# A fused transformer block on one core: values of two small attentions taken from the stationary side, and a new order of the steps

## The chip, the cores and the metric

The kernel is one program on 1 core of one Trainium2 chip. The metric is the device time of a launch in microseconds (us), lower is better: 2002.59 us before the change, the median of 3 runs (2002.2 to 2004.92). The core has five engines with instruction streams of their own, which meet only at semaphores: TensorE (PE in the rows; its weight loads are PEld), VectorE (DVE), ScalarE (ACT), GpSimd (POOL) and SyncE (SP), which here only issues DMAs.

## The reference

Two layers run over `x` and `ctx`, both (128, 64, 128) in float32, so 8192 tokens in 128 sequences of 64.

```
# layer 0: attention of x on ctx, 16 heads of 64, rotary positions, then residual and layer norm
q, k, v = rope(x @ Wq), rope(ctx @ Wk), ctx @ Wv
x = layernorm(x + softmax(q k^T / 8, masked by m0) v @ Wo) * gamma + beta          # eps 1e-3
# layer 1: 16 heads of 8
h = x + mha(rms(x, n1), rms(x, n1), mask m1, sa_w*)                                # self attention
h = h + mha(rms(h, n2), ctx, mask m2, ca_w*)                                       # cross attention
hn = rms(h, n3)
out = h + shared_ffn(hn) + sum over the 2 best of 8 experts of gate * expert_ffn(hn)  # hidden 512, silu
```

Everything is float32. A sequence attends within its own 64 tokens only.

## The kernel before

512 tokens (four tiles of 128, two sequences each) make a group; there are 16 groups. A main loop takes one group after another. One pass of it (an iteration) works on four groups at once, each in another stage: projections and rotary positions of the group two ahead (stage C), the first attention and layer norm of the next one (Z), the two small attentions of this one (A), and shared feed-forward and routing of the one before (B). Behind the loop comes an expert phase: 136 tiles of rows, fetched from a queue in memory by expert, go through two matmuls each (lines 1268 to 1289), and at last three parts are added up per group.

The order of the steps in an iteration is written out by hand for each engine, in the table `ORDER` (from line 49). A step is a name like `S-2.1`: kind, attention, tile. Attention 0 is the big one (heads of 64), 1 and 2 are the small ones (heads of 8). Each engine runs its list strictly in order and waits at semaphores in it. The kinds that matter here:

- `S-a.t`: scores of a tile. TensorE adds the mask and multiplies (lines 1087, 1098, 1105) into `score`, which is one buffer for all attentions; VectorE takes the row maximum (830) and subtracts it (835); ScalarE takes the exponential (623). TensorE may start the next `S` once VectorE has subtracted.
- `PT`: eight 128x128 transposes of the probabilities (1120) into the two halves of `turn`, and two ScalarE copies to `probT` (635).
- `PV-1.t`, `PV-2.t`: probabilities times values for the small attentions (1148). The stationary operand is a 64 column part of `probT`, and `v1` (18 columns for two heads: 8 values and a one each) streams; the ones give the sum of the row. The result stands tokens by head columns in `turn[:, 0]`. VectorE takes the reciprocal of 16 sums (879) and multiplies 128 columns (885) into `o1`.
- `ON`: TensorE turns `o1` (1172) and ScalarE copies it to `o1T` (699), since the next matmul needs head columns on the partitions.
- `W-1.t`, `W-2.t`: the output matrix (1161) and the residual add on VectorE (866). `W-0.t` is the same for the big attention (1158, 860), with the statistics of the layer norm.
- `QK-n`: projection of 128 rotary columns (1054); VectorE multiplies by cosine (815) and sine (822), SP moves the partner rows by DMA, GpSimd adds them (517). `S-0.0` of the next iteration needs the last of these.
- `SM` sums and inverts the rows of attention 0 (846, 851); `LN` applies the layer norm (871, 873); `LG` is the choice of two experts, some 22 small VectorE instructions (895 to 922), `RK` their places in the queue (929 to 934); `UP`, `DN` shared feed-forward; `V` values of attention 0 (1063); `QV`, `KM` projections and masked keys of the small attentions; `XN`, `RN`, `HX`, `HN` normalised inputs; `LD` turns the loaded inputs.

`QK`, `V`, `QV`, `HN`, `LG`, `UP`, `DN` and `LD` share three PSUM banks in turn (`bank_uses`), `W`, `XN`, `ON` and `RK` the one bank `work`; a bank is free again when the step that reads it is done.

## Time and profile before

| | |
|---|---|
| median of 3 runs | 2002.59 us (2002.2 to 2004.92) |
| the profiled execution | 2007.91 us, its span 2006.2 us |
| mean granted TensorE clock | 0.931 of full |
| busy: PE, PEld, DVE, ACT, POOL | 1777.6, 1260.5, 1478.4, 1196.1, 1013.3 us |
| chain of waits, by engine | PE 55%, DVE 18%, issue 7%, ACT 7%, POOL 7%, DMA 3%, SPq 2% |

The profile is of one execution. Busy time of PE contains matmuls that overlap, so 89% busy is no measure of what it could still take. A step's length is best read from start to start of neighbouring rows in a stretch without gaps. Twelve iterations between 211.2 us and 1393.5 us hold all stages and repeat within 1.7 us; the expert phase runs from about 1690 to 1940 us.

### The profile page before, as it was taken

The page shows a single profiled execution, that of the slowest core. Times are in us where ns is not written, and L with a number is a line of the kernel's source. Part 1 is how long each engine was busy: PE and PEld are TensorE (multiplying, and loading weights), DVE is VectorE, ACT ScalarE, POOL GpSimd, SP SyncE. Part 2 cuts the span into 40 slices and gives each one's busy share as a digit, 9 for nine tenths or more (in the row PEclk, how much of TensorE's full clock was granted, in tenths as well). Part 3 has the DMA queues.
Part 4 walks back from the last instruction along what each step waited for, and adds up shares of the span by engine and source line. Part 5 has one row for each costly group of instructions (what it writes and reads, how often), then busy time and mean ns, then how long its engine had stood idle before and what let it go on. Part 6 is the DMA issues. An engine that isn't in the chain of part 4 may idle for free.

```text
span 2006.2 us, 57126 instructions
## 1 busy us (share of the span) xinstructions
PE 1777.6 (89%) x21732; PEld 1260.5 (63%) x21732; DVE 1478.4 (74%) x2928; ACT 1196.1 (60%) x2609; POOL 1013.3 (51%) x962
## 2 busy tenths in 40 slices
PE   5889999898989898989899989898988767999990
PEld 2546666665656565656566656565656545999990
DVE  4768787877878787979696968787876534777772
ACT  0457666766666666666666666666667552555540
POOL 3445555555554555555554546464644232555554
PEclk7889999999999898989898999898989878999995
DMA  6432222222222222222222222222220202432227
GB/s 169 98 79 50 69 58 73 70 64 67 66 67 65 72 57 72 57 72 57 72 57 71 63 66 68 61 68 61 71 52 10 96 12 60 119 103 72 71 58 252
DMA packets 131818, 147.69 MB, mean 74 GB/s; under 512 B 44496, under 2 KB 101456, under 8 KB 131280
## 3 DMA queue, kind: packets, MB, share of 16 engines
q1 hardware_dynamic: 110736, 115.88, 23.3%
q0 software_dynamic: 8448, 17.45, 2.7%
q10 hardware_dynamic: 12368, 10.71, 1.6%
q8 instruction: 180, 2.95, 0.6%
q14 instruction: 86, 0.70, 0.1%
HBM read 47.89 MB, written 26.89 MB: 37 GB/s over the span
## 4 chain that ended last, share of the span: by engine, by line
PE 55%; DVE 18%; issue 7%; ACT 7%; POOL 7%; DMA 3%; SPq 2%; POOLq 0%; ACTq 0%; DVEq 0%
PE banks L1289 6%; PE turn L1148 6%; PE turn L1120 5%; PE banks L1063 5%; PE banks L1054 5%; PE banks L1105 4%; DVE rowmax L830 4%; DVE prob L835 4%; POOL k L548 4%; PE work L1158 3%; PE banks L1276 3%; PE work L1276 3%; PE banks L1227 3%; PE banks L1087 2%; ACT probT L635 2%
## 5 line engine op out<-in xcount | busy, mean ns | idle before, releaser
L830 DVE TENSOR_REDUCE rowmax<-banks 128x16 f32<-128x1024 f32 x192 | 233.2, 1215 | 163.0 <-PE banks L1098 117.6
L623 ACT ACTIVATE prob<-prob 128x1024 f32<-128x1024 f32 x192 | 203.0, 1058 | 158.4 <-DVE prob L835 158.4
L635 ACT COPY probT<-turn 128x512 f32<-128x512 f32 x384 | 206.8, 589 | 63.8 <-PE turn L1120 62.9
L835 DVE TENSOR_TENSOR prob<-banks,rowmax 128x1024 f32<-128x1024 f32 x192 | 235.0, 1224 | 6.6
L523 POOL TENSOR_TENSOR prob<-prob,rowinv 128x1024 f32<-128x1024 f32 x64 | 121.6, 1899 | 201.4 <-DVE rowinv L851 201.3
L1120 PEld LDWEIGHTS turn<-ident_s,prob 128*128 128x128 f32 x1536 | 178.3, 146 | 71.2 <-ACT prob L623 38.8
L557 POOL DMA_INDIRECT queue<-packed,slot x128 | 128.6, 1005 | 183.2 <-DVE slot L934 151.9
L1120 PE MATMUL turn<-ident_s,prob 128*128 128x128 f32 x1536 | 211.4, 282 | 5.1 <-POOL prob L523 4.6
L616 ACT COPY v<-banks 64x512 f32<-64x512 f32 (+1 forms) x320 | 152.1, 495 | 91.4 <-PE banks L1063 88.3
L573 POOL DMA_INDIRECT parts<-residual,dst x136 | 134.6, 990 | 133.4 <-DVE residual L1003 129.8
L517 POOL TENSOR_TENSOR qk<-qk,part_m 128x512 f32<-128x512 f32 x128 | 161.2, 1275 | 59.2 <-DMA part_m<-part_s 59.0
L1148 PEld LDWEIGHTS turn<-v,probT 128*64 128x64 f32 x4096 | 131.8, 138 | 78.6 <-ACT probT L635 38.9
L822 DVE TENSOR_TENSOR part_s<-banks,sin_s 128x512 f32<-128x512 f32 x256 | 174.0, 680 | 7.1 <-POOL qk L517 6.1
L517 POOL TENSOR_TENSOR wide<-wide,part_m 128x512 f32<-128x512 f32 x128 | 161.7, 1278 | 33.7 <-DMA part_m<-part_s 33.1
L548 POOL TENSOR_SCALAR k<-kp,headmask_s 128x512 f32<-128x512 f32 x96 | 149.0, 1562 | 54.5 <-ACT kp L662 54.4
L1148 PE MATMUL turn<-v,probT 128*64 128x18 f32 x4096 | 143.3, 212 | 16.7 <-ACT probT L635 16.7
L1063 PE MATMUL banks<-wv_s,cT 128*128 128x512 f32 x256 | 151.9, 723 | 3.5 <-DVE part_s L822 3.5
L1054 PE MATMUL banks<-xT,wq_s 128*128 128x512 f32 x256 | 137.5, 637 | 9.2 <-DVE part_s L822 7.1
L1289 PE MATMUL banks<-nT,part_s 128*128 128x128 f32 x1088 | 143.8, 275 | 0.7 <-ACT nT L764 0.7
L1010 DVE SCALAR_TENSOR_TENSOR hid<-hid,banks 128x512 f32<-128x512 f32 x136 | 93.5, 688 | 66.9 <-ACT hid L757 65.6
L533 POOL TENSOR_TENSOR rstd<-meansq,halves 128x1 f32<-128x1 f32 x128 | 71.1, 555 | 141.2 <-ACT square L689 141.1
L1105 PE MATMUL banks<-k,q 64*64 64x512 f32 x1024 | 141.2, 625 | 0.0
(149 smaller groups left out, 3795.9 us busy)
## 6 DMA issues: line engine op xcount, KB each, us to landing
part_m<-part_s SPq DMA_DIRECT2D x512, 128.0 KB, 2.4
prob<-queue SPq DMA_DIRECT2D x136, 65.0 KB, 1.9
k<-parts SPq DMA_DIRECT2D x32, 256.0 KB, 4.1
x_s<-in_x SPq DMA_DIRECT2D x16, 256.0 KB, 3.2
c_s<-in_ctx SPq DMA_DIRECT2D x16, 256.0 KB, 3.4
residual<-in_x SPq DMA_DIRECT2D x16, 256.0 KB, 2.9
m_s<-in_m SPq DMA_DIRECT2D x32, 128.0 KB, 3.0
base<-acc ACTq DMA_DIRECT2D x16, 256.0 KB, 3.6
```

The source lines that it names most:

```text
L517: done(nc.gpsimd.tensor_tensor(into, into, part_m[:, n % 4], ALU.add), "pool_qk")
L548: ins = nc.gpsimd.tensor_scalar(k1[:, :, hh], kp[:].rearrange("p (b s) -> p b s", b=B), headmask_s[:, hh:hh + 1], None, ALU.mult)
L623: done(nc.scalar.activation(pr, pr, ACT.Exp, scale=float((D1 if a else D0) ** -0.5)), stream("act_exp", a))
L635: done(nc.scalar.copy(probT[:, 4 * half:4 * half + 4], turn[:, half, :]), stream("act_pt", a))
L830: link(nc.vector.tensor_reduce(rowmax[:], sc, AX.X, ALU.max), "A" if a else "Z")
L835: done(nc.vector.tensor_tensor(pr, sc, rowmax[:].unsqueeze(2).to_broadcast([P, H, S]), ALU.subtract), stream("dve_sub", a))
L1054: done(nc.tensor.matmul(pj(step, 0), w[:, n % NC0], src, start=True, stop=True), "pe_qk")
L1063: ins = nc.tensor.matmul(pj(step, n), cT[:, iz % 3, t * P:(t + 1) * P], wv_s[:, half * 512:(half + 1) * 512], start=True, stop=True)
L1105: ins = nc.tensor.matmul(score[b * S:(b + 1) * S, hp], q1[rows, ts + b * S:ts + b * S + S], k1[rows, 2 * t + b].rearrange("p h k -> p (h k)"),
L1120: ins = nc.tensor.transpose(turn[:, half, j * P:(j + 1) * P], prob[:, half_of_ring(a, t, g), jj * P:(jj + 1) * P], ident_s[:])
L1148: ins = nc.tensor.matmul(turn[b * S:(b + 1) * S, 0, j * w:(j + 1) * w], probT[:, j, b * S:(b + 1) * S], v1[:, t, b, j].rearrange("p c d -> ...
L1289: ins = nc.tensor.matmul(banks[:, j % 4, c * P:(c + 1) * P], w1b[:, j % 2, c * P:(c + 1) * P], xTe[:, j % 2], start=True, stop=True)
```

## The change

The two small attentions swap the sides of their value product. The stationary operand is now a 32 column part of the values, `probT` streams, and the result comes out with head columns on the partitions, tokens along the row. For this `v1` is padded: each pair of heads has 32 columns, 16 of values and 16 of zeros, and a part for an odd pair starts 16 columns earlier, so that its values land in the upper half of the 32 rows and both pairs add up in the same rows. Four parts cover the 128 rows of PSUM. The row sums come from a second set of matmuls with a table of ones, `head_of`, which writes each head's sum onto all 8 of its rows. So there are 8 matmuls over 128 columns (sums) and 16 over 64 columns (values) per tile, where there were 16 over 18 columns.

VectorE then takes the reciprocal of 128x128 sums and multiplies 128x128 values straight into `o1T`. Step `ON` is gone on TensorE and ScalarE, with its two semaphores; `W` waits for VectorE. To make room, some small tables lie inside other buffers, and part of the routing constants is loaded later, ahead of the expert weights. The lists in `ORDER` are all new.

```diff
     "pe": """
-    XN-1.0 V-0 XN-1.1 HN S-0.0 XN-1.2 LD UP-0 UP-1 XN-1.3 UP-2 UP-3 QV-1 QK-0 QK-1 QK-2 LG PT-0.0 QK-3 DN-0 S-1.0
+    V-0 XN-1.0 XN-1.1 S-0.0 HN XN-1.2 LG XN-1.3 LD QV-1 QK-0 QK-1 QK-2 QK-3 UP-0 RK UP-1 S-1.0 PT-0.0 UP-2 UP-3 QK-4
...
-        v1 = sb("v1", [P, TILES, 2, NC0, 2, D1 + 1])
-        inv1 = sb("inv1", [P, H])
-        o1, o1T = sb("o1", [P, P]), sb("o1T", [P, P])
+        v1 = sb("v1", [P, TILES, 2, NC0, 2, 2 * D1])
+        head_of = sb("head_of", [P, 2, 2, 2 * D1])
+        inv1, o1T = sb("inv1", [P, P]), sb("o1T", [P, P])
...
+            sp.dma_start(late_s, route[:, 8 + 2 * (tokens // P):]).then_inc(s_late, 16)
             sp.dma_start(w1_s, w1[:, HC:].rearrange("p c d -> p (c d)")).then_inc(s_exp, 16)
...
-                    elif kind == "ON":
-                        a, t = step[1:]
-                        after(act, "pe_on", ia, TILES * (a - 1) + t)
-
-                        if t or a > 1:
-                            after(act, "pe_w1", ia, tile(a, t) - 1)
-                        elif not is_zero(ia):
-                            after(act, "pe_w1", ia - 1, 2 * TILES - 1)
-                        done(nc.scalar.copy(o1T[:], work[:, 0:P]), "act_on")
...
                         after(dve, "pe_pv1", ia, TILES * (a - 1) + t)
-                        o = turn[:, 0, 0:H * (D1 + 1)].rearrange("p (h d) -> p h d", h=H)
-                        link(nc.vector.reciprocal(inv1[:], o[:, :, D1]), "A")
+                        link(nc.vector.reciprocal(inv1[:], turn[:, 0, P:2 * P]), "A")
...
-                        done(nc.vector.tensor_tensor(o1[:].rearrange("p (h d) -> p h d", h=H), o[:, :, 0:D1],
-                                                     inv1[:].unsqueeze(2).to_broadcast([P, H, D1]), ALU.mult), "dve_on")
+                        done(nc.vector.tensor_tensor(o1T[:], turn[:, 0, 0:P], inv1[:], ALU.mult), "dve_on")
...
                             after(pe, "act_pt1", ia, 2 * tile(a, t) + 1)
-                            for j in range(NC0):
-                                for b in range(2):
-                                    w = 2 * (D1 + 1)
-                                    ins = nc.tensor.matmul(turn[b * S:(b + 1) * S, 0, j * w:(j + 1) * w],
-                                                           probT[:, j, b * S:(b + 1) * S],
-                                                           v1[:, t, b, j].rearrange("p c d -> p (c d)"), start=True, stop=True)
...
+                            def head_columns(table, odd):
+
+                                return table[:, 2 * D1 * odd:2 * D1 * (odd + 2)]
+
+                            sums = head_of[:].rearrange("p n z d -> p (n z d)")
+                            for odd in range(2):
+                                for k in range(NC0 // 2):
+                                    nc.tensor.matmul(turn[32 * k:32 * k + 32, 0, P:2 * P], head_columns(sums, odd), probT[:, 2 * k + odd],
+                                                     start=not odd, stop=True, skip_group_check=True)
+                            for b in range(2):
+                                for odd in range(2):
+                                    for k in range(NC0 // 2):
+                                        pair = v1[:, t, b, 2 * k:2 * k + 2].rearrange("p n z d -> p (n z d)")
+                                        ins = nc.tensor.matmul(turn[32 * k:32 * k + 32, 0, b * S:(b + 1) * S], head_columns(pair, odd),
+                                                               probT[:, 2 * k + odd, b * S:(b + 1) * S],
+                                                               start=False, stop=True, skip_group_check=True)
                             done(ins, "pe_pv1")
...
-                            after(pe, "act_on", ia, TILES * (a - 1) + t)
+                            after(pe, "dve_on", ia, TILES * (a - 1) + t)
                             ins = nc.tensor.matmul(work[:, 0:P], o1T[:], l1w_s[:, 4 * (a - 1) + 3], start=True, stop=True)
```

TensorE, where one iteration ends and the next begins, before: from `PT-2.3` (1120) on to `S-0.0` (1087, 1098); `work` and `turn` are PSUM banks, `xn` the normalised input that is turned.

```order
L1120 MATMUL turn<-ident_s,prob 128x128 x8
L1161 MATMUL work<-l1w_s,o1T 128x128
L1148 MATMUL turn<-v1,probT 64x18 x16
L1172 MATMUL work<-ident_s,o1 128x128
L1161 MATMUL work<-l1w_s,o1T 128x128
L1167 MATMUL work<-ident_s,xn 128x128
L1063 MATMUL banks<-wv_s,cT 128x512 x2
L1167 MATMUL work<-ident_s,xn 128x128
L1193 MATMUL banks<-ident_s,packed 128x128 x4
L1087 MATMUL banks<-bias,ident_b 64x512 x4
```

The same place after the change:

```order
L1111 MATMUL turn<-ident_s,prob 128x128 x8
L1166 MATMUL work<-l1w_s,o1T 128x128
L1147 MATMUL turn<-probT,head_of 32x128 x8
L1153 MATMUL turn<-probT,v1 32x64 x16
L1166 MATMUL work<-l1w_s,o1T 128x128
L1054 MATMUL banks<-wv_s,cT 128x512 x2
L1172 MATMUL work<-ident_s,xn 128x128 x2
L1078 MATMUL banks<-bias,ident_b 64x512 x4
```

The turn of `o1` is gone, the values of attention 0 (`V-0`) come ahead of the first turn of `xn`, and the turn of `packed` (`HN`) comes behind the scores.

VectorE at the start of an iteration, before: from `S-0.0` on, where `hid` is the shared feed-forward, `rowsum` and `rowinv` are `SM-0`, and `wide` and `part_s` are `QK-0`.

```order
L830 TENSOR_REDUCE rowmax<-banks 128x16
L835 TENSOR_TENSOR prob<-banks,rowmax 128x1024
L940 SCALAR_TENSOR_TENSOR hid<-hid,banks 128x512 x4
L846 TENSOR_REDUCE rowsum<-prob 128x16
L851 RECIPROCAL rowinv<-rowsum 128x16
L815 TENSOR_TENSOR wide<-banks,cos_s 128x512
L822 TENSOR_TENSOR part_s<-banks,sin_s 128x512
```

The same place after the change:

```order
L822 TENSOR_REDUCE rowmax<-banks 128x16
L827 TENSOR_TENSOR prob<-banks,rowmax 128x1024
L885 COPY packed<-packed 128x4x128
L887 COPY lg<-banks 128x32
L890 TENSOR_REDUCE top1<-lg 128x4
L891 TENSOR_TENSOR eq<-lg,top1 128x32
```

The choice of experts (`LG`) now stands right behind the first scores, ahead of the feed-forward, `SM-0` and the first `QK` steps.

VectorE from `S-1.2` to `S-1.3`, before: `h` with `residual` and `stats` is `W-0.0`, `inv1` and `o1` are `PV-1.1`.

```order
L830 TENSOR_REDUCE rowmax<-banks 128x16
L835 TENSOR_TENSOR prob<-banks,rowmax 128x1024
L815 TENSOR_TENSOR wide<-banks,cos_s 128x512
L822 TENSOR_TENSOR part_s<-banks,sin_s 128x512
L860 TENSOR_TENSOR h<-residual,work 128x128
L862 BN_STATS stats<-h 128x6
L863 BN_AGGR moments<-stats 128x2
L864 TENSOR_SCALAR var0<-moments 128x1
L866 TENSOR_TENSOR h<-h,work 128x128
L879 RECIPROCAL inv1<-turn 128x16
L885 TENSOR_TENSOR o1<-turn,inv1 128x128
```

The same place after the change:

```order
L822 TENSOR_REDUCE rowmax<-banks 128x16
L827 TENSOR_TENSOR prob<-banks,rowmax 128x1024
L858 TENSOR_TENSOR h<-h,work 128x128
L870 RECIPROCAL inv1<-turn 128x128
L876 TENSOR_TENSOR o1T<-turn,inv1 128x128
```

The `QK` step and `W-0.0` have left this stretch, and the reciprocal is over 128 columns instead of 16.

## Rows read from the trace of the kernel before

**Rows 1.** Busy by stretch: length, then PE, PEld, DVE, ACT, POOL, clock, DMA, GB/s

```profile
918.80:1017.36 98.56, 92.37 (x1214) 61.93 (x1214) 79.02 (x147) 66.32 (x147) 53.47 (x50) 0.95 0.27 66
991.40:996.40 5.00, 3.80 (x7) 1.73 (x8) 0.99 (x4) 2.98 (x12) 3.20 (x4) 0.55 0.49 146
```

**Rows 2.** Timeline of DVE, score steps S-1.0, S-0.2, S-2.3, S-0.0, S-1.0: start, length, instruction

```profile
918.80 1.22 DVE L830 TENSOR_REDUCE rowmax<-banks 128x16 f32<-128x1024 f32 x1
...
945.22 1.22 DVE L830 TENSOR_REDUCE rowmax<-banks 128x16 f32<-128x1024 f32 x1 [0.44 <-PE banks L1098]
...
982.61 1.22 DVE L830 TENSOR_REDUCE rowmax<-banks 128x16 f32<-128x1024 f32 x1 [0.46 <-PE banks L1105]
...
999.72 1.23 DVE L830 TENSOR_REDUCE rowmax<-banks 128x16 f32<-128x1024 f32 x1 [6.80 <-PE banks L1098]
...
1017.36 1.22 DVE L830 TENSOR_REDUCE rowmax<-banks 128x16 f32<-128x1024 f32 x1
```

**Rows 3.** Timeline of PE, end of one iteration and start of the next

```profile
988.65 1.11 PE L1148 MATMUL turn<-v,probT 128*64 128x18 f32 x32 [0.59 <-ACT probT L635]
990.53 0.30 PE L1172 MATMUL work<-ident_s,o 128*128 128x128 f32 x1 [0.77 <-DVE o L885]
991.28 0.46 PE L1161 MATMUL work<-l1w_s,o1T 128*128 128x128 f32 x2 [0.45 <-ACT o1T L699]
992.94 0.45 PE L1167 MATMUL work<-ident_s,xn 128*128 128x128 f32 x1 [1.20 <-ACT xn L705]
993.18 3.74 PE L1063 MATMUL banks<-wv_s,cT 128*128 128x512 f32 x4
...
997.92 0.64 PE L1087 MATMUL banks<-bias,ident_b 64*64 64x512 bf16 x4
```

**Rows 4.** Timeline of PE, single steps at the full clock

```profile
924.70 1.11 PE L1148 MATMUL turn<-v,probT 128*64 128x18 f32 x32
925.74 0.41 PE L1087 MATMUL banks<-bias,ident_b 64*64 64x512 bf16 x4
...
927.99 1.88 PE L1063 MATMUL banks<-wv_s,cT 128*128 128x512 f32 x4
...
939.74 0.27 PE L1172 MATMUL work<-ident_s,o 128*128 128x128 f32 x1
939.85 1.04 PE L1120 MATMUL turn<-ident_s,prob 128*128 128x128 f32 x8
...
950.01 1.16 PE L1137 MATMUL turn<-probT,v 64*64 64x64 f32 x64 [0.30 <-ACT probT L635]
```

**Rows 5.** Groups of instructions, whole run: busy us, mean ns, idle before

```profile
L885 DVE TENSOR_TENSOR o<-turn,inv 128x128 f32<-128x128 f32 x128 | 37.3, 291 | 4.4
L879 DVE RECIPROCAL inv<-turn 128x16 f32<-128x16 f32 x128 | 31.3, 245 | 26.3 <-PE turn L1148 26.3
L851 DVE RECIPROCAL rowinv<-rowsum 128x16 f32<-128x16 f32 x64 | 16.2, 253 | 2.2
L917 DVE RECIPROCAL g<-den 128x4 f32<-128x4 f32 x16 | 2.9, 178 | 0.6
L1148 PEld LDWEIGHTS turn<-v,probT 128*64 128x64 f32 x4096 | 131.8, 138 | 78.6 <-ACT probT L635 38.9 <-issue 36.1
L699 ACT COPY o1T<-work 128x128 f32<-128x128 f32 x128 | 34.3, 268 | 104.5 <-PE work L1172 104.4
```

**Rows 6.** Timeline of DVE, start of an iteration: QK-0, QK-1, first of LG

```profile
909.44 0.69 DVE L815 TENSOR_TENSOR qk<-banks,cos_s 128x512 f32<-128x512 f32 x1 [0.39 <-PE banks L1054]
...
910.65 0.68 DVE L815 TENSOR_TENSOR qk<-banks,cos_s 128x512 f32<-128x512 f32 x1
...
913.04 0.49 DVE L895 COPY packed<-packed 128x512 f32<-128x512 f32 x1
```

**Rows 7.** Timeline of DVE and of POOL, the last QK steps of an iteration

```profile
988.14 0.68 DVE L822 TENSOR_TENSOR part_s<-banks,sin_s 128x512 f32<-128x512 f32 x1
...
994.26 2.48 POOL L517 TENSOR_TENSOR qk<-qk,part_m 128x512 f32<-128x512 f32 x2 [0.62 <-DMA part_m<-part_s]
```

More of the change, by code:

```diff
@@ L128, in bank_uses @@
             n += 1
[L129 removed]
+        if s[0] in ("W", "XN", "RK"):
             uses[(s, 0)] = "work"
@@ L377, in readers @@
                 return [("act_xn", TILES * (step[1] - 1) + step[2])]
-            if kind == "ON":
-                return [("act_on", TILES * (step[1] - 1) + step[2])]
             if kind == "PT":
@@ L1167, in iteration @@
                         done(nc.tensor.transpose(work[:, 0:P], xn[:, t % 2], ident_s[:]), "pe_xn")
-                    elif kind == "ON":
-                        a, t = step[1:]
-                        free()
-                        after(pe, "dve_on", ia, TILES * (a - 1) + t)
-                        done(nc.tensor.transpose(work[:, 0:P], o1[:], ident_s[:]), "pe_on")
                     elif kind == "QV":
```

101 lines of the change are left out of this document (51 added, 50 removed).

## The prediction, written before the changed kernel ran

> **What bounds the kernel now.** I read the busy time by stretch first. One iteration takes 98.56 us, and in it PE is busy 92 us and DVE 79 us [rows 1]. That names PE, but the busy time of PE holds overlaps. So I went to the timeline and laid step against step. From start to start the PE steps of an iteration add up to 85 us (`QK` 0.86, `V` 1.72, `S` 1.2 to 1.3, `PT` 0.9, `PV` 1.05, `W-0` 1.8, `QV` 2.6, `UP` 0.86, `DN` 3.7 and small ones), and the DVE steps to 79 us (`S` 2.4, `QK` 1.2, `SM` 1.4, `W-0` 0.9, `LN` 1.6 and small ones). Both are well short of 98.6, so neither engine bounds the whole: they hand work to each other through the one score buffer, and the time is lost where one runs dry. DVE shows where. It waits 6.8 us for the first scores of a new iteration [rows 2], and in that place the PE rows have waits of 0.59, 0.77, 0.45 and 1.20 us one behind the other: a chain from the last `PV` through VectorE, the turn of `o1`, the ScalarE copy and `W`, and then a wait for `xn` [rows 3]. Behind these the granted clock is 0.55 over 5 us, between the levels of 1.2 and 2.4 GHz, and `V-0` takes 3.74 us where another tile's takes 1.88 [rows 1, 3, 4]. The reader is to see that PE is short of work here, not of speed. The expert phase is not touched by the change.
>
> I cut an iteration at three DVE rows: from `S-2.3` to the next `S-1.0` 34.75 us, from `S-1.0` to `S-0.2` 26.42 us, from `S-0.2` to `S-2.3` 37.39 us [rows 2]. Together they are 98.56 us.
>
> **The value product on PE.** Before it takes 1.04 us per tile from start to start (924.70 to 925.74) [rows 4]. After there are 24 matmuls, 48 passes, since a float32 matmul shows as two. If the four column parts run side by side, each streams as much as the `PV` of attention 0, which has four parts in flight too, with 64 passes in 1.16 us at most [rows 4]. Bounds: a quarter less than now, as 48 passes stand to 64 in that row (about 0.8 us), and, if nothing runs side by side, some 3.5 us. I take 1.04 us, no change, as the row with four parts is the nearest.
>
> **The turn and its copy.** `ON` costs PE 0.11 us (939.74 to 939.85) [rows 4], 8 times an iteration, about 0.9 us; ScalarE loses 8 copies of 268 ns [rows 5], which nothing waited for except `W`. The real gain is in the chain, below.
>
> **The reciprocal.** This is what speaks against the change. It grows from 16 to 128 columns. Of 4 columns it takes 178 ns and of 16 columns 253 ns [rows 5], so 6.25 ns for each column. A multiply over 128 columns takes 291 ns in all [rows 5], so this is not the usual 1 ns per column. From 245 ns, 112 columns more are 700 ns: 0.95 us. Bounds: 0.29 us, if it ran as the multiply does, and 1.2 us, if the slope were a third steeper than these two points. I take 0.95. A `PV` on DVE, both instructions, goes from 0.49 to 1.19 us; 8 of them add 5.6 us to the 79 us of DVE. PE's load falls to 84 us, DVE's rises to 85: the two are level, and a stall of either is now a stall of both. The multiply also frees `turn` 0.7 us later for the next `PT`.
>
> The Trainium skill (VectorE: DVE Perf Modes, First, the fixed hardware budget) has the reciprocal as an iterated divide with a repeat count of 8; 8 cycles of its 0.96 GHz would be an estimated 8.3 ns per column and 1.2 us in all. The two rows here show 6.25, and I stay with them.
>
> **The end of an iteration, step by step (DVE `S-2.3` = 0).** Scores done at 2.4; exponential 3.5; `PT-2.3` waits for `turn`, which the longer `PV-2.2` frees at 4.0, and is done at 4.9; `W-2.2`; copies; `PV-2.3` 5.8 to 6.8; DVE comes to it after `LN-3` and `W-2.2`, 7.2 to 8.4; `W-2.3` 8.8; `V-0` follows at once, since it waits for none of these, to 10.6; the two turns of `xn` fit behind. But `S-0.0` waits for the last `QK` steps. Before, 6.1 us pass from the sine of `QK-15` to the GpSimd adds, for its DMA, and the two adds take 2.5 us [rows 7]. After, the sine starts at 4.6, so the adds end at 13.2, and DVE starts `S-0.0` at 14.6. Before it was 17.1 (982.61 to 999.72) [rows 2]. So 2.5 us go, and the wait of 6.8 us becomes one of about 5.
>
> **The start of an iteration.** Behind `S-0.0` DVE has now, without a gap I can find: scores 2.4, copy and choice of experts 5.6 (913.04 to 918.80 before, with a small wait) [rows 2, 6], `SM-0` 1.4, four `QK` of 1.2 (909.44 to 910.65) [rows 6], `RK` 0.9, two `UP` 1.2. That is 16.3 us, so `S-1.0` comes at 30.9, against 34.75: 3.9 us less. Four waits for `UP` (1.1 us in all) go with it. `HN` and `LG` on PE come just in time behind the ScalarE copies of `V-0`, and the masked keys are ready 3 us early.
>
> **`S-1.0` to `S-0.2`.** DVE's steps add up to 24.4 us before, with 2.0 us of waits, and to 26.9 us after: plus 2.8 for four `PV`, `UP` twice in, `RK` and `DN` out. The `QK` steps stand so that no stretch between two scores is overfull. I carry 1.1 us of waits: 28.0 us, 1.6 us more than before.
>
> **`S-0.2` to `S-2.3`.** Here PE has the more, 35.5 us against 32.2 before, since `DN` (3.7 us) moved in and four turns went out. DVE has 33. Before, 5 us were lost: a wait of 2 us for DVE ahead of `S-2.2` and a spell at the lower clock behind it. After, following the steps, I find 2.1 us of waits: 37.6 us, 0.2 more.
>
> **Sum.** 30.9 + 28.0 + 37.6 = 96.5 us an iteration, 2.1 less. Thirteen iterations hold all stages and two hold most; I count 14: 29 us. Where the small attentions run alone at the end, 4 or 8 tiles in a row, nothing covers the longer reciprocal, and it takes the place of turn and copy one for one; I add 3 us for that and the longer preparation. Net 26 us: 2007.9 - 26 = 1982 for a profiled execution. The one of before lies 5.3 us above the median of the runs, so by the runs 2002.6 - 26 = 1977 us. The moved constants, the ones table and the padded `v1` cost nothing in the loop: they are written once at the start beside the first loads, and the late load lies ahead of the expert weights, where DMA is nearly idle.
>
> **Rivals.**
> - *DVE becomes the bound, slower.* My walk assumes that the new order lowers DVE's idle time from 19.6 us to about 12. If the first stretch gains nothing, because the clock falls there as before and the turns of `xn` arrive late behind `HX` and `V-0` on ScalarE, an iteration takes 34.7 + 28.0 + 37.6 = 100.3 us: 14 x 1.8 = 25 us more, 2028 us. It decides from 5.6 us: so much idle time has to go to pay for the reciprocals. For it: levels of 84 and 85 us. Against: the 6.8 us wait starts in a chain that is plainly cut [rows 3]. 20%.
> - *The parts don't run side by side.* Then 8 tiles each take 2.5 us more on PE: 14 x 20 = 280 us more, some 2290 us. Against it: in 1.04 us PE did 32 weight loads of 138 ns each [rows 4, 5], which is 4.4 us of loads, in two column halves of all 128 rows; so loads do overlap between column parts. The Trainium skill (TensorE: Matmul & The Clock Gate, Part 3, The mechanism) says that a weight load overlaps running matmuls only when its row group differs; here every part uses all row groups, so by that rule this rival would hold. The rows speak against the rule. 4%.
> - *The reciprocal is cheap,* 0.29 us at 128 columns. DVE then keeps its 79 us, and 5 us more can go per iteration: 1977 - 70 = 1907 us. Against: three rows with one slope [rows 5]. 4%.
> - *It cancels.* The stretches that gain and those that lose come out equal: 1999 to 2006 us. 9%.
>
> **Chances.** The forecast 63%, with its own range of 1958 to 1995 us. Runs of this kernel differ by up to 0.2% (4 us), and less than that is no change. Faster 67%, same 9%, slower 24%. The range reaches up into the first rival and down past the forecast by the uncertainty of 2 us an iteration: 1950 to 2020 us.
>
> **What would show it.** In the changed profile: the value product at 1.0 us from start to start; the reciprocal at 0.95 us; DVE busy 84 to 85 us an iteration; the wait ahead of the first scores at about 5 us; the three stretches at 31, 28 and 38 us. I am wrong if the second stretch takes over 30 us, or if the clock stays low past the first scores of an iteration and the first stretch stays near 34.

## The result, and the profile after

The changed kernel takes **1974.86 us** (median of 4 runs, 1966.45 to 1979.94), and the kernel before, on the same chip, 2003.68 us (median of 4 runs, 2002.2 to 2004.92). The ratio is 0.9852, with a 95% interval of 0.981 to 0.9895: faster by 1.5%, between 1.0 and 1.9%. The forecast was 1977 us. The profiled execution took 1979.94 us, with a span of 1978.1 against 2006.2.

The busy time of the engines, from the page of the kernel after:

```profile
PE 1734.3 (88%) x23652; PEld 1230.1 (62%) x23652; DVE 1495.1 (76%) x2928; ACT 1157.6 (59%) x2417; POOL 1012.9 (51%) x963
```

The chain that ended last is PE for 68% of the span and DVE for 15%, where it was 55 and 18%.

**One iteration.** This is the view of [rows 1] for the kernel after, in an iteration at the full clock, cut at the DVE steps `S-2.3`, `S-0.0`, `S-1.0`, `S-0.2` and `S-2.3` (length, then busy time of PE, PEld, DVE, ACT, POOL, clock, DMA share, GB/s):

```profile
864.65:959.98 95.33, 87.89 (x1332) 58.38 (x1332) 79.46 (x148) 63.84 (x134) 53.42 (x50) 1.00 0.27 68
864.65:879.67 15.02, 10.08 (x195) 7.01 (x196) 8.26 (x19) 9.27 (x28) 8.14 (x10) 1.00 0.33 85
879.67:894.94 15.27, 13.86 (x74) 7.30 (x74) 14.35 (x41) 11.51 (x25) 6.52 (x4) 1.00 0.19 43
894.94:923.73 28.79, 28.22 (x513) 18.50 (x511) 26.88 (x40) 18.68 (x35) 14.41 (x15) 1.00 0.30 72
923.73:959.98 36.25, 35.74 (x556) 25.57 (x555) 29.97 (x51) 24.38 (x49) 24.36 (x22) 1.00 0.27 68
```

The reader is to see three things. The stretch from `S-2.3` to `S-1.0` fell from 34.75 us [rows 2] to 15.02 + 15.27 = 30.29; the second rose from 26.42 to 28.79; the third fell from 37.39 to 36.25. The clock is 1.00 in every stretch, where [rows 1] has 0.95 over the iteration. And DVE is busy 79.46 us, as before (79.02).

This is one of the shortest iterations. Twelve of them, from `S-2.3` to `S-2.3`, have a mean of 96.2 us, against 98.5 before; the three stretches have means of 31.1, 28.9 and 36.2 us, against 34.9, 26.4 and 37.1. From `S-2.3` to `S-0.0` seven take 15.0 to 15.3 us and five 15.7 to 16.1, and in five of the twelve the granted clock there is below full (0.89 to 0.96).

**New instructions.** A value product on PE (first all sums, then the values, then the next step), and the groups of the reciprocal and of its multiply on DVE, whole run:

```profile
904.41 0.65 PE L1147 MATMUL turn<-probT,head_of 128*32 128x128 f32 x16
904.87 0.63 PE L1153 MATMUL turn<-probT,v 128*32 128x64 f32 x32
905.43 0.41 PE L1078 MATMUL banks<-bias,ident_b 64*64 64x512 bf16 x4
```

```profile
L870 DVE RECIPROCAL inv<-turn 128x128 f32<-128x128 f32 x128 | 121.4, 949 | 49.8 <-PE turn L1153 49.4
L876 DVE TENSOR_TENSOR o1T<-turn,inv 128x128 f32<-128x128 f32 x128 | 37.3, 292 | 4.4
```

The product takes 905.43 - 904.41 = 1.02 us (before 1.04, [rows 4]) and the reciprocal 949 ns.

**The end of an iteration** (the place of [rows 3, 7], in the iteration that follows the one above), timeline of the kernel after, PE, POOL and DVE (start, length, instruction, and in brackets the wait ahead of it):

```profile
969.13 0.46 PE L1166 MATMUL work<-l1w_s,o1T 128*128 128x128 f32 x2 [1.49 <-DVE o1T L876]
969.43 1.89 PE L1054 MATMUL banks<-wv_s,cT 128*128 128x512 f32 x4
...
970.43 0.55 POOL L534 TENSOR_TENSOR rstd<-meansq,halves 128x1 f32<-128x1 f32 x1 [2.02 <-ACT square L690]
970.95 2.49 POOL L518 TENSOR_TENSOR qk<-qk,part_m 128x512 f32<-128x512 f32 x2
...
973.58 0.41 PE L1078 MATMUL banks<-bias,ident_b 64*64 64x512 bf16 x4 [1.36 <-POOL qk L518]
...
974.99 1.23 DVE L822 TENSOR_REDUCE rowmax<-banks 128x16 f32<-128x1024 f32 x1 [4.67 <-PE banks L1089]
```

`V-0` takes 1.89 us, where it took 3.74 [rows 3]; the wait ahead of the first scores is 4.67 us, where it was 6.80 [rows 2].

**Where the 28 us are.** The first `S-0.0` of the full iterations comes 8.4 us sooner (202.68 against 211.12). From it to the thirteenth the kernel after takes 1155.3 us (to 1358.01) and the one before 1181.7 (to 1392.83): 12 full iterations give 26.4 us, 2.2 each. From there to the expert phase (first matmul of line 1276 at 1669.2 against 1697.6) the kernel after takes 6.4 us longer. 8.4 + 26.4 - 6.4 = 28.4 us, and the expert phase adds nothing. The 12 iterations are not equal: from 95.1 to 97.8 us, mean 96.3.

### The profile page after: what moved, and what is told of

The parts are those of the page before. It is cut to its first block, busy times and chain, and to the rows that moved or that the text cites. A ratio compares the mean times of both kernels' runs of the same rounds, so it can differ in the third digit from the quotient of the medians.

```text
span 1978.1 us, 60506 instructions
## 1 busy us (share of the span) xinstructions
PE 1734.3 (88%) x23652; PEld 1230.1 (62%) x23652; DVE 1495.1 (76%) x2928; ACT 1157.6 (59%) x2417; POOL 1012.9 (51%) x963
## 4 chain that ended last, share of the span: by engine, by line
PE 68%; DVE 15%; issue 5%; POOL 4%; DMA 3%; ACT 3%; SPq 1%; POOLq 0%; ACTq 0%; DVEq 0%
PE turn L1111 8%; PE banks L1045 8%; PE banks L1289 6%; PE work L1163 6%; DVE inv L870 4%; PE banks L1054 4%; PE turn L1128 3%; PE banks L1089 3%; PE banks L1276 3%; PE work L1276 3%; PE banks L1237 3%; PE banks L1227 3%; PE banks L1096 3%; PE turn L1147 3%; PE turn L1153 2%
## 5 line engine op out<-in xcount | busy, mean ns | idle before, releaser
L1111 PEld LDWEIGHTS turn<-ident_s,prob 128*128 128x128 f32 x1536 | 170.4, 141 | 160.2 <-issue 111.8
L1111 PE MATMUL turn<-ident_s,prob 128*128 128x128 f32 x1536 | 205.9, 277 | 39.8 <-DVE o1T L876 37.9
L827 DVE TENSOR_TENSOR prob<-banks,rowmax 128x1024 f32<-128x1024 f32 x192 | 235.1, 1224 | 6.6
L617 ACT COPY v<-banks 64x512 f32<-64x512 f32 x256 | 147.9, 578 | 48.2 <-PE banks L1054 45.9
L870 DVE RECIPROCAL inv<-turn 128x128 f32<-128x128 f32 x128 | 121.4, 949 | 49.8 <-PE turn L1153 49.4
L1045 PE MATMUL banks<-xT,wq_s 128*128 128x512 f32 x256 | 132.3, 631 | 12.4 <-DVE part_s L814 7.0
L1045 PE MATMUL banks<-cT,wk_s 128*128 128x512 f32 x256 | 132.4, 613 | 5.3 <-DVE part_s L814 3.7
L1289 PEld LDWEIGHTS banks<-nT,part_s 128*128 128x128 f32 x1088 | 134.5, 195 | 0.2 <-issue 0.2
L1096 PE MATMUL banks<-k,q 64*64 64x512 f32 x1024 | 134.4, 599 | 0.0
L1054 PE MATMUL banks<-wv_s,cT 128*128 128x512 f32 x256 | 126.6, 618 | 7.1 <-DVE part_s L814 7.0
```

The costliest lines, as they stand in the source:

```text
L827: done(nc.vector.tensor_tensor(pr, sc, rowmax[:].unsqueeze(2).to_broadcast([P, H, S]), ALU.subtract), stream("dve_sub", a))
L870: link(nc.vector.reciprocal(inv1[:], turn[:, 0, P:2 * P]), "A")
L1045: done(nc.tensor.matmul(pj(step, 0), w[:, n % NC0], src, start=True, stop=True), "pe_qk")
L1054: ins = nc.tensor.matmul(pj(step, n), cT[:, iz % 3, t * P:(t + 1) * P], wv_s[:, half * 512:(half + 1) * 512], start=True, stop=True)
L1096: ins = nc.tensor.matmul(score[b * S:(b + 1) * S, hp], q1[rows, ts + b * S:ts + b * S + S], k1[rows, 2 * t + b].rearrange("p h k -> p (h k)"),
L1111: ins = nc.tensor.transpose(turn[:, half, j * P:(j + 1) * P], prob[:, half_of_ring(a, t, g), jj * P:(jj + 1) * P], ident_s[:])
```

## The experiments

The theory: the gain comes from the change as a whole, the value product without a turn together with an order that fits it, and it is made at the end of an iteration, in the chain from the last `PV` to the first scores (the rows above already give half of it, 2.4 of 4.5 us, to the part behind these scores). Rivals: the order alone carries it; the mathematics alone carry it; or it is an effect of something that neither names.

Every ratio is to the kernel before, run beside the kernel in question. Its median there was 2005.9 to 2009.5 us, where it was 2003.7 beside the kernel after; so a difference of some 6 us or less to the kernel after is not settled by the times.

### The two halves, each alone

**New mathematics, old order.** The lists of the kernel before, without the `ON` entries:

```diff
-    V-0 XN-1.0 XN-1.1 S-0.0 HN XN-1.2 LG XN-1.3 LD QV-1 QK-0 ...
+    XN-1.0 V-0 XN-1.1 HN S-0.0 XN-1.2 LD UP-0 UP-1 XN-1.3 ...
```

> The new value product, reciprocal and missing turn under the order lists of before, with the ON steps struck out. Theory A (the order carries the gain, the new product alone only swaps costs): VectorE gets 5.6 us more an iteration at places chosen for short reciprocals, the turn and its copy give back about as much, so 1995 to 2020 us. Theory B (the missing turn and copy are the gain, and the new lists only tidy up): 1980 to 1988 us.

Measured: 2020.19 us, ratio 1.0066 (1.0041 to 1.0091). Slower than before, at the upper end of theory A.

**Old mathematics, new order.** The lists of the kernel after, with `ON` ahead of the next `PT` or `W`:

```diff
-    ... PV-2.2 W-2.1 PT-2.3 W-2.2 PV-2.3 W-2.3
+    ... PV-2.2 W-2.1 ON-2.2 PT-2.3 W-2.2 PV-2.3 ON-2.3 W-2.3
```

> The kernel before (18 column products, turn of o1, ScalarE copy) under the new order lists, with each ON put in ahead of the next PT or W. Theory A (the order carries the gain): V-0 fills the wait at the start of an iteration and LN and the choice of experts stay clear of GpSimd adds, so 1975 to 1988 us. Theory B (the product carries it): 1998 us or more.

Measured: 2098.51 us, ratio 1.0439 (1.0396 to 1.0482), with iterations of about 104 us: in theory B's open range. This is no fair test of an order: `ON-2.1` takes the one `work` bank, which is only free when DVE has added `W-2.0` to `h`, and that stands behind `S-2.3` on DVE. So it was run again with that one step moved:

```diff
-    ... PV-2.1 S-2.3 W-2.0 PV-2.2 QK-15 ...
+    ... W-2.0 PV-2.1 S-2.3 PV-2.2 QK-15 ...
```

> The kernel before in its mathematics (16-column reciprocal, turn ON of o1 and its copy) with the order of the changed kernel, ON put in ahead of the next PT or W, and in VectorE's list W-2.0 moved ahead of PV-2.1, so that no ON waits for a W behind S-2.3. Theory A: the order alone carries the gain, and the run without W-2.0 moved was slow through that one wait only: 1970 to 1990 us. Theory B: the order is worth something only with the turns gone, as they need the one work bank: 2010 us or more, with waits of 1 us and more ahead of ON.

Measured: 2010.44 us, ratio 1.0029 (1.0014 to 1.0043). Theory B, with its 2010 us. The two halves cost 0.7 and 0.3%, and both together give 1.5%: with these two orders neither is worth anything without the other. The new order was made for the new product; whether a third order would serve the old mathematics, or a third the new, was not tried. The stretches say where the time lies. New mathematics in the old order, an iteration and its part from `S-2.3` to `S-0.0`, columns as above:

```profile
887.60:986.05 98.45, 89.06 (x1332) 58.52 (x1332) 83.84 (x149) 64.24 (x138) 53.50 (x50) 0.98 0.27 64
887.60:904.53 16.93, 12.65 (x201) 8.26 (x201) 9.22 (x20) 9.81 (x27) 8.63 (x11) 0.90 0.39 99
```

The same two rows of the old mathematics in the new order with `W-2.0` moved:

```profile
976.94:1075.93 98.99, 92.30 (x1212) 62.44 (x1212) 74.72 (x147) 66.31 (x142) 53.51 (x50) 0.95 0.27 65
976.94:993.92 16.98, 12.81 (x166) 9.03 (x167) 6.74 (x16) 8.92 (x29) 8.13 (x10) 0.80 0.29 74
```

From there to `S-1.0` they take 18.04 and 17.16 us. So both have 34 to 35 us from `S-2.3` to `S-1.0`, as before; only the pair has 30.3 (means of twelve iterations: 34.9 before, 35.2 and 34.0 in the halves, 31.1 in the pair). The other two stretches take 63.5 and 64.9 us together in these two kernels, 63.8 before and 65.0 after. And the granted clock from `S-2.3` to the first scores is 0.80 with the old mathematics in either order; with the new in the old order 0.90 in this iteration, and 0.81 in the two of 17.65 and 17.68 us that stand before and behind it; in the kernel after 1.00 in seven iterations of twelve. The timeline of PE in that place, old mathematics in the new order:

```profile
982.18 0.33 PE L1172 MATMUL work<-ident_s,o 128*128 128x128 f32 x1 [1.65 <-DVE h L866]
...
984.20 1.90 PE L1148 MATMUL turn<-v,probT 128*64 128x18 f32 x32 [0.59 <-ACT probT L635]
986.87 0.45 PE L1172 MATMUL work<-ident_s,o 128*128 128x128 f32 x1 [0.77 <-DVE o L885]
...
988.33 3.09 PE L1063 MATMUL banks<-wv_s,cT 128*128 128x512 f32 x4
```

After the waits for the turn, `PV-2.3` takes 1.90 us (1.11 at the full clock) and `V-0` 3.09 (1.89). The new order has taken the wait of 1.20 us for `xn` away from ahead of `V-0`; the new mathematics take two of the three hand-overs of `o1` away. With either left, the clock falls there in the iterations read here. These two steps at the lower clock are 2.0 us longer, as much as this part is longer than in the kernel after (16.98 against 15.01). Which wait brings the clock down is not shown: the kernel after has a wait of 1.49 us too, ahead of the last `W`, and `V-0` behind it takes 1.89 us.

The part behind the first scores has another cause in each half. Old mathematics in the new order, PE, and then the row of busy time of the new mathematics in the old order:

```profile
996.16 0.30 PE L1167 MATMUL work<-ident_s,xn 128*128 128x128 f32 x1 [1.72 <-ACT xn L705]
```

```profile
904.53:922.57 18.04, 17.70 (x154) 11.51 (x155) 15.39 (x37) 13.40 (x27) 7.81 (x5) 1.00 0.13 30
```

In the first, PE stands 1.72 us for ScalarE (0.58 in the kernel after), and the clock is 0.90 over the part. In the second the clock is full and PE is busy nearly throughout, since the old order has more TensorE steps here: it is the placing of the work, not the clock.

The DVE column adds up as the prediction's sum, and more: new mathematics +4.8 us an iteration (83.84 against 79.02), new order -4.3 (74.72), both +0.4. The kernel with 74.72 us of DVE is the one with 98.99 us an iteration. DVE's level by itself does not decide here.

### V-0 and the turn of xn

The new order has `V-0` ahead of `XN-1.0`. Put back:

```diff
-    V-0 XN-1.0 XN-1.1 S-0.0 HN ...
+    XN-1.0 V-0 XN-1.1 S-0.0 HN ...
```

> The changed kernel with one swap on TensorE: the first turn of xn ahead of V-0, as it was before. Theory A (V-0 fills a wait that sets the end): TensorE waits about 1 us more for xn in each iteration and the clock falls there, 8 to 20 us more than the changed kernel. Theory B (S-0.0 waits for the GpSimd adds of the last QK steps anyway, 1.36 us in the trace after): under 4 us.

Measured: 1983.96 us, ratio 0.9878 (0.9849 to 0.9907). PE in that place:

```profile
781.05 0.45 PE L1172 MATMUL work<-ident_s,xn 128*128 128x128 f32 x1 [1.20 <-ACT xn L697]
781.29 3.51 PE L1054 MATMUL banks<-wv_s,cT 128*128 128x512 f32 x4
...
877.86 0.30 PE L1172 MATMUL work<-ident_s,xn 128*128 128x128 f32 x1 [1.20 <-ACT xn L697]
878.09 1.96 PE L1054 MATMUL banks<-wv_s,cT 128*128 128x512 f32 x4
```

The wait of 1.20 us is back, and in the first of these two iterations `V-0` behind it takes 3.51 us at a granted clock of 0.55, nearly as in [rows 3]. In the second, with the same wait, `V-0` takes 1.96 us and the clock stays full. So such a wait does not always bring the clock down, and what decides is not shown. The swap costs little: from `S-2.3` to the first scores the mean is 16.2 us against 15.4. PE would have waited 1.36 us for GpSimd's adds here, and now finds them done. The time is 9 us above the kernel after, at the lower end of theory A, but the intervals overlap, so what the order of these two steps is worth is not settled.

### Column parts side by side

The order of the matmuls of one value product, changed so that those of one 32-column part follow each other:

```diff
-  for odd in range(2):
-      for k in range(NC0 // 2):            # sums, from head_of
+  for k in range(NC0 // 2):
+      for odd in range(2):
...
-  for b in range(2):
-      for odd in range(2):
-          for k in range(NC0 // 2):        # values, from v1
+  for k in range(NC0 // 2):
+      for b in range(2):
+          for odd in range(2):
```

> The changed kernel with the matmuls of the value product in another order: first all those of one 32-column part, then all of the next, so that neighbours in TensorE's queue stand in the same columns. The sums are the same. Theory A: the short 1.02 us of 48 passes comes from parts in different columns, whose weight loads and passes overlap; in line each pass waits for its own load, and the product takes 2 to 3.5 us from start to start, 8 of them 8 to 20 us an iteration, the run 2090 to 2290 us. Theory B: the loads overlap whatever the columns, for another reason; the product stays at 1.0 to 1.3 us and the run at 1966 to 2000 us.

Measured, one run: 2047.69 us. PE, one product:

```profile
941.86 0.67 PE L1147 MATMUL turn<-probT,head_of 128*32 128x128 f32 x16
942.32 1.37 PE L1153 MATMUL turn<-probT,v 128*32 128x64 f32 x32
943.62 0.41 PE L1078 MATMUL banks<-bias,ident_b 64*64 64x512 bf16 x4
```

The 32 value passes take 1.30 us where they took 0.56; the product is 1.76 us, between the two theories, and the run some 68 us longer in span (2045.9 against 1978.1). 8 x 0.74 = 5.9 us an iteration, and an iteration here is 100.65 us against 95.33, 5.3 more (means 101.1 against 96.2, 4.9 more). So alternating column parts do overlap, and in line they do so less: 18 ns from pass to pass against 41. Each weight load is 110 ns long in either, so loads overlap even within one part. By the rule of the Trainium skill that the prediction set against its rows (TensorE: Matmul & The Clock Gate, Part 3, The mechanism), loads for all row groups would not overlap the running matmuls, and 48 loads of 110 ns one behind the other are an estimated 5.3 us; the trace has 1.02 and 1.76. The measurement decides.

### The price of the reciprocal

A copy in its place (the division of the second attentions is left out), and then the reciprocal twice (its count of linked steps, `LINKS`, goes with it):

```diff
-link(nc.vector.reciprocal(inv1[:], turn[:, 0, P:2 * P]), "A")
+link(nc.vector.tensor_copy(inv1[:], turn[:, 0, P:2 * P]), "A")
```

> The changed kernel with a copy of the 128 columns of sums in place of their reciprocal (128 times). It leaves out the division of the second attentions. The copy should take about 0.3 us, as the multiply over 128 columns does, so VectorE loses some 0.66 us x 8 = 5.3 us an iteration. Theory A: the reciprocals stand on the path that sets the end, and 14 iterations give 60 to 85 us: 1890 to 1915 us. Theory B: TensorE (88 us busy of 95.3) and the hand-overs are what the iteration waits for now, the reciprocals cost only where PT waits for their multiply: 15 to 40 us, 1935 to 1960 us. If it is under 10 us, the reciprocal of 0.95 us was free.

```diff
 link(nc.vector.reciprocal(inv1[:], turn[:, 0, P:2 * P]), "A")
+link(nc.vector.reciprocal(inv1[:], turn[:, 0, P:2 * P]), "A")
```

> The changed kernel with each reciprocal of the second attentions done twice, one behind the other (128 times 0.95 us more on VectorE, 7.6 us an iteration; the result is the same). Theory A (VectorE has no room left): 14 x 7.6 = 106 us more and some for the lone attentions, 2075 to 2095 us. Theory B (of its 16 us of idle time part takes it up): 40 to 70 us more, 2015 to 2045 us. Under 20 us more would say that the reciprocal stands beside other work everywhere.

Measured: the copy 1944.82 us, ratio 0.9694 (0.9663 to 0.9726); twice 2109.0 us, ratio 1.0515 (1.0484 to 1.0546). The copy, an iteration and its first half-stretch:

```profile
950.32:1042.98 92.66, 87.65 (x1332) 58.32 (x1333) 74.48 (x147) 63.80 (x134) 53.65 (x50) 1.00 0.29 70
950.32:963.93 13.61, 10.08 (x195) 7.01 (x196) 6.93 (x18) 9.26 (x28) 8.29 (x10) 1.00 0.35 90
```

Twice, the same:

```profile
922.74:1027.68 104.94, 92.03 (x1332) 61.89 (x1332) 86.93 (x156) 64.16 (x134) 53.22 (x50) 0.93 0.26 62
922.74:941.72 18.98, 13.14 (x195) 9.42 (x196) 10.24 (x21) 8.30 (x26) 6.84 (x9) 0.73 0.26 66
...
958.80:990.92 32.12, 29.47 (x522) 19.47 (x522) 30.35 (x44) 19.05 (x37) 15.81 (x15) 1.00 0.27 63
```

The price is not the same in both directions. Between the single iterations shown 5.0 us of DVE less give 2.7 us, and by the means of the iterations only 1.7 (94.5 against 96.2); the run is 1.6% shorter. 7.5 us more cost 9.6 us in the iteration shown, and 7.9 by the means (104.1 against 96.2): all of their length. The dearest place for a reciprocal is again the end of the iteration: by the means two of 0.95 us cost 2.9 us there (18.3 against 15.4), at a clock of 0.73 in the iteration shown. From `S-1.0` to `S-0.2` four more reciprocals, 3.8 us, cost 3.3, and DVE is at its limit: 30.35 us busy of 32.12. For the copy theory B held. For the doubled reciprocal even the figure of A (2075 to 2095 us) was passed.

### What the first scores wait for

The prediction put the wait down to the DMA of `QK-15`. First, `QK-15` on DVE right behind `S-2.3`:

```diff
-    ... S-2.3 W-2.0 PV-2.2 QK-15 W-2.1 ...
+    ... S-2.3 QK-15 W-2.0 PV-2.2 W-2.1 ...
```

> The changed kernel with QK-15 on VectorE moved right behind S-2.3, ahead of W-2.0 and PV-2.2, so that its DMA and the GpSimd adds end 1.2 us or more earlier. Theory A (these adds gate the first scores of an iteration, 1.36 us of TensorE waiting in the trace after): 0.8 us an iteration, 8 to 15 us less than the changed kernel. Theory B (the delayed PV-2.2 lengthens the chain to W-2.3 and V-0 by as much): within 4 us of it.

Measured: 1979.13 us, ratio 0.9858 (0.9826 to 0.9889), no gain, as theory B says: the adds start 11.5 us behind `S-2.3`, where they started at 11.0. POOL in that place:

```profile
773.62 0.55 POOL L534 TENSOR_TENSOR rstd<-meansq,halves 128x1 f32<-128x1 f32 x1 [2.01 <-ACT square L690]
774.14 2.48 POOL L518 TENSOR_TENSOR qk<-qk,part_m 128x512 f32<-128x512 f32 x2
```

No wait for the DMA stands ahead of the adds; they come late because the power that makes `rstd` of `W-2.3` stands ahead of them on GpSimd, and it waits for ScalarE's square. So that was moved, alone and with `QK-15` early:

```diff
-    ... W-2.2 W-2.3 QK-14 QK-15 LN-2 LN-3        (GpSimd)
+    ... W-2.2 QK-14 QK-15 W-2.3 LN-2 LN-3
```

> The changed kernel, with GpSimd's part of W-2.3 (the power that gives rstd) behind the adds of QK-14 and QK-15 instead of ahead of them. Theory A: these two adds are what the first scores of an iteration wait for, and they stand behind W-2.3's power, which waits 2.0 us for ScalarE's square. Then the adds start when their DMA has landed, near 969.0 to 970.0 where it was 970.95, and the first scores come 1.0 to 1.3 us earlier (PE has both turns of xn done at 972.3, and no more can be had); 14 iterations make 14 to 18 us, so 1957 to 1961 us, S-2.3 to S-0.0 13.7 to 14.2 us. Theory B: the DMA of QK-15 is the later of the two; the adds start at 970.5 or later and the time stays within 1970 to 1978 us. Theory C: the rstd of W-2.3 is now 2.5 us late, h of the last tile with it, and the time rises to 1985 us or more.

> As the kernel with GpSimd's W-2.3 behind QK-14 and QK-15, and besides QK-15 on VectorE stands right behind S-2.3, so that its DMA lands some 4 us earlier. Theory A (GpSimd's order is the gate, the DMA the next one): the adds start before 968 us in the place where they started at 970.95, the first scores are held by the turns of xn alone, S-2.3 to S-0.0 is 13.7 to 14.3 us and the time 1955 to 1963 us, no worse than with the GpSimd order alone. Theory B (PV-2.2, delayed by QK-15, sets the chain on PE): S-2.3 to S-0.0 stays at 15.3 to 15.6 us, time 1975 to 1982 us as with QK-15 early alone.

Measured: the GpSimd order alone 2013.84 us, ratio 1.0023 (1.0009 to 1.0038); with `QK-15` early 1983.28 us, ratio 0.9879 (0.9858 to 0.9901). The first scores do come earlier in most iterations, 14.1 to 14.3 us behind `S-2.3`, as theory A says. But the GpSimd order alone makes the kernel slower, as theory C says, and with `QK-15` early it is not faster than the kernel after: neither theory of that run has the time. The GpSimd order alone:

```profile
990.82 2.54 POOL L518 TENSOR_TENSOR qk<-qk,part_m 128x512 f32<-128x512 f32 x2 [1.60 <-DMA part_m<-part_s]
...
993.90 1.28 ACT L703 ACTIVATE packed<-h,rstd 128x128 f32<-128x128 f32 x4 [1.25 <-POOL rstd L534]
...
1000.68 0.19 DVE L887 COPY lg<-banks 128x32 f32<-128x32 f32 x1 [2.94 <-PE banks L1199]
```

The adds now wait for their DMA and start 10.0 us behind `S-2.3`, where they started at 11.0: without `rstd` ahead of them the DMA lets them start 0.9 us sooner, and no more. `rstd` is late, `HX` on ScalarE with it, then `XN-1.2` and the logits, and DVE stands 2.94 us. With `QK-15` early `rstd` comes in time, but a smaller form of the same stays. Its rows of busy time, first scores to `S-1.0`, and 6 us within:

```profile
881.04:898.30 17.26, 15.16 (x75) 8.85 (x75) 14.74 (x42) 13.16 (x27) 6.52 (x4) 0.90 0.27 69
882.00:888.00 6.00, 4.34 (x20) 3.70 (x21) 4.28 (x16) 4.16 (x10) 0.00 (x0) 0.73 0.22 66
```

and PE there:

```profile
883.38 0.30 PE L1172 MATMUL work<-ident_s,xn 128*128 128x128 f32 x1 [1.82 <-ACT xn L697]
```

PE has done the scores sooner and stands 1.82 us for ScalarE, which copies `V-0` before it makes the next `xn`; the clock falls, and what was 15.27 us becomes 17.26. In the kernel after the scores come 0.7 us later, that wait is 0.58 us, and the clock stays. So the wait of 4.67 us ahead of the first scores, which looks like the thing to attack, has a second chain of nearly the same length beside it, through ScalarE. It is also what holds the old mathematics in the new order, above. Whether another order on ScalarE (`xn` of `XN-1.2` ahead of the copies of `V-0`) would free both was not tried.

### Why LayerNorm's steps got shorter

Groups of the kernel before, whole run (L871 and L873 are the two normalising steps on DVE, L908 the gap of the two top logits):

```profile
L871 DVE SCALAR_TENSOR_TENSOR h<-h,moments,gamma_s 128x128 f32<-128x128 f32 x64 | 63.5, 992 | 4.9 <-POOL rstd L530 3.8
L873 DVE SCALAR_TENSOR_TENSOR h<-h,rstd,beta_s 128x128 f32<-128x128 f32 x64 | 36.2, 566 | 2.3
L908 DVE TENSOR_TENSOR gap<-top 128x4 f32<-128x4 f32 x16 | 11.2, 701 | 0.5
```

The same LayerNorm steps of the kernel after (`gap` there: 2.6 us, 162 ns each):

```profile
L863 DVE SCALAR_TENSOR_TENSOR h<-h,moments,gamma_s 128x128 f32<-128x128 f32 x64 | 23.0, 359 | 0.0
L865 DVE SCALAR_TENSOR_TENSOR h<-h,rstd,beta_s 128x128 f32<-128x128 f32 x64 | 22.6, 353 | 2.3
```

62.7 us of DVE are gone for the same work. The timeline of the kernel before shows what the long ones stand beside (POOL and DVE; the next L871, 1.36 us at 963.27, stands so beside an addition L517):

```profile
960.76 1.89 POOL L523 TENSOR_TENSOR prob<-prob,rowinv 128x1024 f32<-128x1024 f32 x1
961.26 1.54 DVE L871 SCALAR_TENSOR_TENSOR h<-h,moments,gamma_s 128x128 f32<-128x128 f32 x1
```

The DVE instruction starts within the GpSimd one and ends with or just behind it. In the kernel after the LayerNorm steps stand elsewhere in the order: new mathematics in the old order still has 972 ns in this group, the old mathematics in the new order 359 ns, so it is the order. To see whether GpSimd is the cause, its additions of the rotary parts were made one-input copies, once in the kernel before and once in the one after (the addition is left out in both):

```diff
-done(nc.gpsimd.tensor_tensor(into, into, part_m[:, n % 4], ALU.add), "pool_qk")
+done(nc.gpsimd.tensor_copy(into, part_m[:, n % 4]), "pool_qk")
```

> The kernel before, with GpSimd's two-input addition of the rotary parts (L517, 2 x 1.26 us) turned into a one-input copy of the same shape from part_m. It leaves out that addition. Theory A: VectorE's SCALAR_TENSOR_TENSOR of LayerNorm (L871 mean 992 ns, L873 566 ns, gap L908 701 ns) are long because they run beside a GpSimd operation that reads two tensors; with the copy L871 falls to 0.36 to 0.6 us and L873 to 0.36 to 0.45 us, VectorE's busy time falls by some 30 to 60 us, and these three are short wherever no two-input GpSimd instruction runs beside them. Theory B: they are long through their place in the order or anything else on VectorE (their operands, the queue behind); then L871 stays at 0.9 to 1.0 us.

> The changed kernel with GpSimd's two-input additions of the rotary parts (L518) turned into one-input copies from part_m; it leaves out that addition. In the kernel before the same edit took the run from 2007 to 1956 us. Theory A: the new order has taken away what the slow additions cost VectorE's LayerNorm steps, so only the wait ahead of the first scores shrinks, by at most 1.3 us an iteration (until the turns of xn are done), and the run is 1955 to 1968 us; the LayerNorm steps keep their 0.36 us. Theory B: the additions cost the changed kernel as much as the one before, some 3 us an iteration: 1925 to 1940 us.

Measured, one run each: in the kernel before 1955.88 us, in the kernel after 1969.79. Groups of the kernel before with the copy:

```profile
L871 DVE SCALAR_TENSOR_TENSOR h<-h,moments,gamma_s 128x128 f32<-128x128 f32 x64 | 49.9, 780 | 4.9 <-POOL rstd L530 3.8
L873 DVE SCALAR_TENSOR_TENSOR h<-h,rstd,beta_s 128x128 f32<-128x128 f32 x64 | 23.5, 368 | 2.3
```

Both fall, L873 to its short length, and the `gap` step goes from 701 to 346 ns. L871 keeps 780 ns, more than theory A wanted. Two things are left. The two-input multiply L523 was left as it is: in both kernels 14 of the 64 L871 stand beside it and take 1.53 to 1.55 us. And the copy is not free either, though it reads one tensor; in the kernel before with the copy:

```profile
932.72 0.61 POOL L517 COPY qk<-part_m 128x512 f32<-128x512 f32 x1
932.79 0.68 DVE L871 SCALAR_TENSOR_TENSOR h<-h,moments,gamma_s 128x128 f32<-128x128 f32 x1
```

Beside a copy L871 takes 0.68 to 0.76 us in 28 of 29 cases, beside an addition, before, 0.88 to 1.36 in 28 cases (0.43 to 0.45 in 13 that begin in the last 0.3 us of a pair), and 0.34 with nothing beside it. So it is GpSimd's operation beside it that holds the step, and that it reads two tensors is not what decides. The edit also halves GpSimd's own time for this step (1275 to 615 ns), so the 50 us in the kernel before are not the price of the overlap alone. Of the 3.7 us an iteration that it saves there (98.5 to 94.9 by the means), 3.1 lie from `S-0.2` to `S-2.3`, where the clock is 1.00 instead of 0.95.

In the kernel after the run of 1969.79 us lies within the runs of the kernel after (1966.45 to 1979.94), so no gain is shown, and 95.9 us an iteration stand against 96.2. That is theory A's mechanism with the upper end of its range just passed: the new order has taken the price of the additions away, and the LayerNorm steps keep their 359 and 352 ns. The scores come 13.67 us behind `S-2.3` in most iterations, and the stretch behind them grows to 17.34 us, as in the experiment above.

## Why the prediction came out right, and where it did not

- **Value product: right.** Forecast 1.04 us, measured 1.02. That it comes from the side-by-side parts is shown by the reordered product (1.76).
- **Reciprocal: right.** Forecast 0.95 us, measured 0.949. The line through the rows of 4 and 16 columns [rows 5] holds to 128. The estimate of 1.2 us from the Trainium skill's repeat count (VectorE: DVE Perf Modes, First, the fixed hardware budget) was a quarter too high.
- **DVE busy 84 to 85 us an iteration: wrong.** Measured 79.46. The term itself was sized nearly right: 5.6 us forecast, 8 x (949 - 245) ns = 5.6 by the groups, and 4.8 us more busy time with the new mathematics alone. What was missing is the order's -4.3 us, through LayerNorm steps that no longer run beside GpSimd's additions and multiply. The trace of before shows it (a group with mean 992 ns of a 128x128 operation, where the multiply of 128 columns has 291 ns [rows 5]), and it was not read. DVE's idle time did not have to fall from 19.6 us to 12: it fell to 15.9. In the second stretch DVE is busy 26.88 us, as forecast (26.9); in the third 29.97 us, where 33 was forecast.
- **First stretch: forecast 30.9, measured 30.29.** Its first part was put at 14.6 and is 15.0, with the wait of about 5 us at 4.67. But that was luck in part, for the releaser was wrong: not the DMA, which was put at 6.1 us behind the sine and took 5.0 where the adds waited for it, but the `rstd` power ahead of the adds on GpSimd. The second part was put at 16.3 and is 15.27: copy and choice of experts, read as 5.6 us, take 4.65 (977.39 to 982.04), 0.54 of the difference in the `gap` step, which ran beside GpSimd before.
- **The clock.** The prediction named the loss of clock before the first scores but gave the gain to the shorter chain. The experiments show that both count: PE steps at the lower clock are the 2.0 us that the old mathematics lose ahead of the first scores in the new order. They do not show what brings the clock down. And they show the first rival's mechanism at work, `xn` late behind `V-0` on ScalarE, in the old mathematics under the new order and in both runs with another GpSimd order; the kernel after just escapes it.
- **Second and third stretch: forecast 28.0 and 37.6, measured 28.79 and 36.25.** Together 65.6 forecast, 65.04 measured. In the means of twelve the first stretch is 31.1, the second 28.9, the third 36.2. The doubled reciprocal shows the second one to be DVE's.
- **The sum: close, by errors that cancel.** 96.5 us an iteration was forecast; a full-clock iteration is 95.33, and the longer ones bring the mean to 96.3, some with a dip of the clock ahead of or behind the first scores. What follows the full iterations cost 6.4 us, where 3 were put down for the lone attentions, and the start gave 8.4 us that were not in the sum. That these cancel is luck. 14 x 2.1 - 3 = 26 against 28.1 of span measured.
- **The range** of 1950 to 2020 us was wide because of the first rival. The four runs of the kernel after spread over 13 us, and the clock goes with it: the run of 1966.45 us had a mean granted clock of 0.960, that of 1979.94 one of 0.953. (Those before spread over 3 us beside them, but over 16 us among 17 later runs.)

## What to carry to other kernels

A change to the mathematics and the order made for it belong together: test each half, but do not expect the halves to add up, since a chain across engines can keep its length through one wait that is left, and steps behind a wait on TensorE may also run at a lower clock (`V-0` in 1.89 or in 3.1 to 3.7 us). Before adding up an engine's load for the new order, look in the groups for operations that take several times as long as others of their shape, and at what runs beside them; a new order can change those durations. Compare means over all iterations, and not the best one of a kernel with any one of another. And before attacking the longest wait, look for the second chain that ends just ahead of it.
